# Attention scores two key tiles ahead, in three PSUM banks, with the projections in one

## The edit

Scores are issued two key tiles ahead and rotate through banks 0, 1 and 4. All projection units use bank 5. The unit that spreads the shift uses pb0 in place of bank 4. The matmuls at the end of a quarter stay in bank 4.

```diff
--- before.py
+++ after.py
@@ -951,8 +951,8 @@
             WS = A["WQS"] if which == "q" else A["WKS"]
             OUT = Q2 if which == "q" else K2
             nbs = slice(nb * 512, (nb + 1) * 512)
-            bank = b_.ps[4 + nb % 2]
-            b_.wait("t", b_.ps_free[4 + nb % 2])
+            bank = b_.ps[5]
+            b_.wait("t", b_.ps_free[5])
             b_.wait("t", st["dq", h] if which == "q" else st["dk", h])
             for icx in range(IC):
                 if par == 0:
@@ -968,7 +968,7 @@
             b_.wait("v", tk_mm)
             tk_ev = b_.sig("v", E["v"].tensor_copy(out=OUT[rb, nbs], in_=bank[rb, :]))
             st["pe", h, which, nb] = tk_ev
-            b_.ps_free[4 + nb % 2] = tk_ev
+            b_.ps_free[5] = tk_ev
 
         def u_stab(j, nb):
             SRC = Q2 if j == 0 else K2
@@ -1008,15 +1008,15 @@
                                                     op=ALU.add))
             tk_m = b_.seq("v", E["v"].tensor_scalar(out=ms, in0=ms, scalar1=-0.0625,
                                                     scalar2=None, op0=ALU.mult))
-            bank = b_.ps[4]
-            b_.wait("t", b_.ps_free[4])
+            bank = b_.pb[0][:].bitcast(F32)
+            b_.wait("t", b_.pb_free[0])
             b_.wait("t", tk_m)
             tk_bc = b_.sig("t", E["t"].matmul(bank[:, 0:1], A["ONESRF"][:], ms,
                                               start=True, stop=True))
             b_.wait("v", tk_bc)
             st["negm"][h] = b_.sig("v", E["v"].tensor_copy(out=A["NEGM"][:, par:par + 1],
                                                            in_=bank[:, 0:1]))
-            b_.ps_free[4] = st["negm"][h]
+            b_.pb_free[0] = st["negm"][h]
 
         for which in ("q", "k"):
             for nb in range(4):
@@ -1047,9 +1047,11 @@
             tk_av = {}
             tk_sc = {}
 
+            SCB = (0, 1, 4)
+
             def emit_scores(kt):
-                sb_ = b_.ps[kt % 2]
-                b_.wait("t", b_.ps_free[kt % 2])
+                sb_ = b_.ps[SCB[kt % 3]]
+                b_.wait("t", b_.ps_free[SCB[kt % 3]])
                 if par == 0:
                     tk_sc[kt] = b_.sig("t", E["t"].matmul(sb_[:], K2[rb, ts(kt)], Q2[rb, qqs],
                                                           start=True, stop=True))
@@ -1059,17 +1061,18 @@
                                                           tile_position=(64, 0)))
 
             emit_scores(0)
+            emit_scores(1)
             for kt in range(NT):
-                if kt + 1 < NT:
-                    emit_scores(kt + 1)
+                if kt + 2 < NT:
+                    emit_scores(kt + 2)
                 b_.waits("s", [tk_sc[kt], tk_negm])
                 if kt >= 4:
                     b_.wait("s", tk_av[kt - 4])
-                tk_e = b_.sig("s", E["s"].activation(out=ATTS[kt % 4], in_=b_.ps[kt % 2][:],
+                tk_e = b_.sig("s", E["s"].activation(out=ATTS[kt % 4], in_=b_.ps[SCB[kt % 3]][:],
                                                      func=AF.Exp, scale=0.125,
                                                      bias=A["NEGM"][:, par:par + 1]))
                 tk_exp[kt] = tk_e
-                b_.ps_free[kt % 2] = tk_e
+                b_.ps_free[SCB[kt % 3]] = tk_e
                 b_.wait("t", tk_e)
                 tk_av[kt] = b_.sig("t", E["t"].matmul(av[0:65, :], V[:, kt, 65 * h:65 * h + 65],
                                                       ATTS[kt % 4],
```

## What the kernel has to compute

```python
q = (x @ Wq).reshape(B, N, H, Dh)
k = (x @ Wk).reshape(B, N, H, Dh)
v = (x @ Wv).reshape(B, N, H, Dh)
scores = jnp.einsum('bqhd,bkhd->bhqk', q, k) * Dh ** (-0.5)
attn = jax.nn.softmax(scores, axis=-1)
std_out = jnp.einsum('bhqk,bkhd->bqhd', attn, v).reshape(B, N, D)
```

## Where the time went without the edit

| | us |
|---|---|
| measured, median of 2 runs | 13478.97 (13413.6 to 13544.35) |
| the profiled execution, its own time | 13318.93 |
| its span, slowest core (all cores 13258.0 to 13317.2) | 13317.2 |
| TensorE matmul busy | 9331.4 (70%) |
| VectorE busy | 3890.5 (29%) |
| ScalarE busy | 2687.4 (20%) |
| exp of the scores (L1068), 2048 of 687 ns | 1387.5 |
| value matmuls (L1074), 2048 | 1191.8 |
| score matmuls (L1054 and L1057), 2048 | 1130.0 |
| reciprocals (L1080), 128 of 3354 ns | 429.3 |
| heads of the two batches, first to last exp start | 1935.5 to 10125.6, with other stages between |

### Its profile

One profiled execution on the slowest core, in us unless ns is written; L12 is line 12 of the kernel. 1 busy time (PEld: TensorE's weight loads), 2 busy tenths in 40 slices (PEclk: granted clock), 3 DMA queues, 4 the chain that ended last, 5 costly groups with the idle time before them and its releaser, 6 DMA issues.

```text
span 13317.2 us, 104852 instructions; the slowest of 8 cores (13258.0 to 13317.2 us)
## 1 busy us (share of the span) xinstructions
PE 9331.4 (70%) x33373; PEld 3245.5 (24%) x33373; DVE 3890.5 (29%) x7924; ACT 2687.4 (20%) x4311; POOL 1145.2 (9%) x2011
## 2 busy tenths in 40 slices
PE   1079667777779649653797966777777965965388
PEld 1033211111123223211333322111112322321133
DVE  1033123333233430354203313333333332045310
ACT  0010203333330111221111021333332011122111
POOL 0100000000000003200240010000000000410023
PEclk6588666566669859875898976666566976977589
DMA  7510430000000004200242062000000000410024
GB/s 131 139 67 19 69 54 3 2 3 3 5 16 32 18 10 130 68 16 11 73 125 82 20 86 37 3 3 2 3 5 16 32 18 28 125 57 14 12 86 137
DMA packets 315939, 586.64 MB, mean 44 GB/s; under 512 B 116436, under 2 KB 200596, under 8 KB 308248
## 3 DMA queue, kind: packets, MB, share of 16 engines
q0 software_dynamic: 279728, 499.76, 16.8%
q1 hardware_dynamic: 35688, 80.19, 1.8%
HBM read 655.55 MB, written 63.05 MB: 54 GB/s over the span
## 4 chain that ended last, share of the span: by engine, by line
PE 58%; DVE 14%; DMA 13%; issue 7%; ACT 6%; DVEq 1%; POOL 0%; ACTq 0%; SPq 0%; POOLq 0%; PEld 0%; PEldq 0%
PE ps L640 7%; PE ps L1074 7%; PE ps L642 7%; PE ps L1487 6%; DMA LNXP<-w2hp_scr 4%; PE ps L1057 3%; PE ps L1054 3%; DVE DPOOL L1080 3%; PE ps L1507 3%; DMA LNXP<-L_attn_Wt 3%; ACT SCR L1068 2%; PE ps L962 2%; PE ps L959 2%; DVE LNXP L1599 2%; PE ps L1086 2%
## 5 line engine op out<-in xcount | busy, mean ns | idle before, releaser
L1068 ACT ACTIVATE SCR<-ps,NEGM 128x512 bf16<-128x512 f32 x2048 | 1387.5, 687 | 2436.6 <-PE ps L1057 1244.0
L640 PE MATMUL ps<-SCRB,LNXT 128*128 128x512 bf16 x4096 | 1589.5, 388 | 22.4 <-DVE G L612 22.4
L642 PE MATMUL ps<-SCRB,LNXT 128*128 128x512 bf16 x4096 | 1584.1, 387 | 0.0
L1074 PE MATMUL ps<-SCR,LNXP 128*65 128x512 bf16 x2048 | 1191.8, 582 | 173.0 <-ACT SCR L1068 171.5
L1507 PE MATMUL ps<-LNXP,SCRB 128*128 128x512 bf16 x4096 | 983.7, 381 | 147.2 <-DMA LNXP<-w2hp_scr 103.0
L1487 PE MATMUL ps<-LNXT,LNXP 128*128 128x512 bf16 x4096 | 893.0, 379 | 15.0 <-DMA LNXP<-w1pk_scr 14.6
L535 ACT ACTIVATE SCR<-X 128x1024 bf16<-128x1024 f32 x192 | 202.8, 1056 | 3166.7 <-DVEq L95 1884.3
L652 DVE SCALAR_TENSOR_TENSOR X<-ps,G,X 128x512 f32<-128x512 f32 x512 | 384.2, 750 | 1438.7 <-PE ps L646 1438.7
L1080 DVE RECIPROCAL DPOOL<-ps 1x512 f32<-1x512 f32 x128 | 429.3, 3354 | 1111.6 <-PE ps L1074 1108.0
L1493 ACT ACTIVATE SCRB<-ps,B1HC 128x512 bf16<-128x512 f32 x512 | 351.9, 687 | 1873.0 <-PE ps L1487 1873.0
L1518 DVE SCALAR_TENSOR_TENSOR X<-ps,MASK,X 128x512 f32<-128x512 f32 x128 | 87.2, 744 | 1987.1 <-PE ps L1515 1987.1
(11 more groups left out here) (360 smaller groups left out, 8862.5 us busy)
## 6 DMA issues: line engine op xcount, KB each, us to landing
LNXP<-w1pk_scr POOLq DMA_DIRECT2D x512, 256.0 KB, 3.0
LNXP<-w2hp_scr POOLq DMA_DIRECT2D x1024, 128.0 KB, 2.4
SCRB<-wet_scr POOLq DMA_DIRECT2D x32, 2048.0 KB, 7.5
LNXP<-L_attn_Wt POOLq DMA_DIRECT2D x128, 512.0 KB, 6.5
SCRB<-L_ffn_We POOLq DMA_DIRECT2D x8, 2048.0 KB, 24.1
wet_scr<-SCRB SPq DMA_DIRECT2D x8, 2048.0 KB, 10.8
X<-L_attn_x SPq DMA_DIRECT2D x8, 2048.0 KB, 18.8
LNXP<-inwt_scr POOLq DMA_DIRECT2D x64, 256.0 KB, 2.9
```

The lines of the kernel that those rows point to most:

```text
L640: E["t"].matmul(b_.ps[bk0][:], LNXT[:, icx, ts(t)], we[:, icx, 0:512], start=(icx == 0), stop=False)
L642: E["t"].matmul(b_.ps[bk1][:], LNXT[:, icx, ts(t)], we[:, icx, 512:1024], start=(icx == 0), stop=False)
L1068: tk_e = b_.sig("s", E["s"].activation(out=ATTS[kt % 4], in_=b_.ps[kt % 2][:], func=AF.Exp, scale=0.125, bias=A["NEGM"][:, par:par + 1]))
L1074: tk_av[kt] = b_.sig("t", E["t"].matmul(av[0:65, :], V[:, kt, 65 * h:65 * h + 65], ATTS[kt % 4], start=(kt == 0), stop=(kt == NT - 1)))
```

## Expected

TensorE was taken to set the pace in the heads at the low clock; 160 to 171 us of removed waits less 13 us gave some 150, counted as 145, for 13,335 us, range 13,230 to 13,440 us.

## Measured

The kernel now needs 1.9% less time.

| | before | after |
|---|---|---|
| device time, median | 13,528.56 us (10 runs, 13,337.42 to 13,608.2) | 13,250.41 us (11 runs, 13,128.58 to 13,829.25) |
| ratio | | 0.981 (95% interval 0.9752 to 0.9867) |
| span of the slowest core, profiled | 13,317.2 us | 13,132.6 us |
| mean span of the 8 cores, profiled | 13,296.1 us | 13,110.2 us |

The kernel is 1.9% faster, 1.3 to 2.5% by the interval. In some executions one or both dies run at a lower clock, whatever the kernel; the ratio leaves out those that are clearly disturbed, the medians do not.

A forecast was written before the change was run, and what follows sets the result against it.

The forecast's parts named there:

- The main cause: Attention heads: value matmuls waiting for their exp, 171.5 us in 432 waits, which scores two tiles ahead can remove.
- The sum for the heads: Attention heads: 128 quarters at 0.86 us are 110 us, 176 other waits at 0.28 us are 50 us; 160 to 171 us saved.
- In the loop one projection bank suffices: Projections inside the heads' loop: the 0.68 us copy fits between two units, so a single bank causes no wait.
- The step on bank 4: Quarter start: the tail's copy frees bank 4 at 2511.57 us, just as TensorE reaches the third score; no delay.
- The cost ahead of the first head: Eight projections before the first head: each waits about 0.95 us for the previous copy, seven times in two batches, 13 us lost.
- The forecast size, 1.1%: Whole kernel: some 150 us saved, counted as 145, giving 13,335 us; chance of within 2% 0.89.
- the quarter with projections, denser now, is granted the low clock: Heads: pair with projection takes 5.6 us, not 3.47; 470 us lost, about 13,800 us; chance of over 2% slower 0.04.
- the low-clock quarters are lifted to 2.4 GHz: Heads' low-clock quarters: would pay over 2%, not expected as the reciprocal's pause stays; chance of over 2% faster 0.07.

## Looking back

### Why the prediction was right in its cause and short of the measured size

**The main cause is the one that was named.** TensorE takes its matmuls in order, and a value matmul that waited for its exp held up everything behind it: 171.5 us in 432 waits before, 3.5 us in 5 after. The attention heads of the two batches took 3,825 us before and 3,665 us after, within 4 us on all eight cores, so 160 us came out of them. With the three score banks and the single projection bank but the scores only one tile ahead, 170.8 us of waits were back and the heads took 1,912 and 1,915 us: the depth is what matters. With the depth alone, in two banks, the heads took 1,858 and 1,857 us: 109 us come from the depth and 51 us from the third score bank on top of it (with the move to a single projection bank that frees it), which lets a quarter's third score go before the first exp is done. On the dies whose clock did not dip (a mean of 0.731 or more on all four cores), the whole kernel spanned 13,263 us before, 13,152 us with the depth alone, 13,280 us with the banks alone and 13,114 us with both (medians).

The Trainium skill says the same of the order, in "TensorE: Matmul & The Clock Gate", section "Part 2: What happens when you issue a matmul": weight loads may be pulled ahead, but matmuls stay in program order. The trace of before agrees: the eight projection matmuls that needed no exp started at 2563.81 us, behind a value matmul that had waited 0.60 us.

```profile
2563.51 0.38 PE L1074 MATMUL ps<-SCR,LNXP 128*65 128x512 bf16 x1 [0.60 <-ACT SCR L1068]
2563.81 1.91 PE L959 MATMUL ps<-LNXT,POOLC 128*64 128x512 bf16 x8
```

**The sum for the heads (160 us) came out, by terms that were off in both directions.** The prediction added 0.86 us for each of 128 quarters (a wait of 0.50 us at the start, 0.36 us at the end) and 0.28 us for each of 176 waits inside the quarters with projections. These figures are the idle times of the timeline, which count from the modelled end of the matmul before, 0.60 to 0.63 us after its start at the low clock, while matmuls that wait for nothing start about 0.55 us apart. The lost time is read from starts: before, the first value matmul started 1.13 us after the second score and the last one 1.00 us after the one before it, in place of 0.55 us each, 1.03 us for a quarter instead of 0.86 us. The plain quarter fell by 1.09 us. In the projection quarter a round of two pairs and a projection fell by 0.32 us, from 3.47 to 3.15 us, and the waits at its ends were 0.56 and 0.60 us, but a new wait (below) took part of it back, and the quarter fell by 2.49 us where the prediction's terms give about 2.5 us. Against that, the quarter with the norm units (the ones that find the largest squared norms of q and k) fell by 0.39 us and not by 0.86 us, because its end hangs on VectorE; the timeline of after shows it:

```profile
2529.64 0.58 PE L989 MATMUL pb<-DPOOL,ONESB 64*1 64x512 bf16 x1 [0.71 <-DVE DPOOL L982]
2530.32 0.68 DVE L999 TENSOR_REDUCE TMPS<-pb 1x1 f32<-1x512 f32 x1 [0.83 <-PE pb L989]
2531.11 0.15 DVE L1000 TENSOR_TENSOR TMPS<-TMPS 1x1 f32<-1x1 f32 x1
2531.36 3.35 DVE L1083 RECIPROCAL DPOOL<-ps 1x512 f32<-1x512 f32 x1
```

The last value matmul was done at about 2528.9 us, but the reciprocal stands behind the last norm unit in VectorE's queue and starts at 2531.36 us. Time taken from TensorE before that point becomes a wait of 0.71 us for VectorE. The prediction gave all 128 quarters the same saving; that step was wrong for 30 of them. That the sum still met the 160 us is in part luck: the errors cancel.

**"In the loop one projection bank suffices" failed, by a small amount.** It was argued from a round with two pairs between projections. The last projection of a quarter has only the last two value matmuls before it and waits 0.39 us for VectorE to copy out the projection before it, in 30 quarters, about 12 us in all. With the scores only one tile ahead, in the same banks, none of the projections in the loop waited.

**The step on bank 4 held.** The prediction let the third score into bank 4 just as the copy at the end of the quarter before frees it. It does not hold up the first value matmul, which starts 1.53 us after the first score as before.

**The cost ahead of the first head was mis-sized.** The prediction took 13 us for the eight projections ahead of the first head, each of which but the first now waits for the copy of the one before: seven waits of 0.95 us in each of two batches. Before, the stretch took 15.7 to 16.6 us on the eight cores, after the change 23.1 to 25.2 us: 8.5 us more per batch on the mean, 17 us in all. The 160 us of the heads less these 17 us are 143 us. A wait written 0.94 us sets the next matmul 1.10 us later, since it starts 1.32 us behind the last matmul of the projection before instead of 0.22 us; seven of them are 7.7 us. The rest goes with the clock: in most cases the second projection too took 3.5 to 3.6 us, at 1.2 GHz, and not the 1.89 us of the later ones, where before the second took 2.1 to 2.9 us. With the two banks put back for these projections alone, the stretch took 15.7 to 16.6 us again (19 us in the first batch of two cores, whose clock had dipped), and the whole kernel, on the dies without a dip, 15 us less.

**The forecast size, 1.1%, was too small for the measured 1.9%, whose interval of 1.3 to 2.5% it lies outside; the 13,335 us lay in the range that was given, above the measured 13,250 us.** The step that failed is the base. The 145 us were taken from 13,479 us, the median of two runs. The same kernel took 13,275 to 13,278 us in three of seven later runs, and 13,275 - 145 = 13,130 us is what the changed kernel took in its four fastest (13,129 to 13,134 us). Between such runs the change is worth 142 us, 1.1%. Where the span and clock of each core are on record, the dies without a dip spanned 13,250 to 13,273 us before (9 dies) and 13,110 to 13,127 us after (13 dies), 149 us or 1.1% between the medians. The kernel before's other times lie higher, and its profiles show dips of the granted clock in a stage that the change doesn't touch: in the first, two cores had a clock of 0.81 to 0.83 for 220 us of expert matmuls and two others 0.88 for the 200 us behind them, where these four had 0.98 to 1.00 in the profile of the changed kernel; a second profile of the same kernel before had no such dip, 0.96 to 1.00, and a mean span 33 us shorter. Kernels with changed heads showed dips too, down to 0.81 over 400 us. That the dips come and go between executions of one kernel, and that 1.1% is left without them, is shown; that they make up all of the difference between 1.1 and 1.9% is argued, since the single cores of the ten timed runs of the kernel before behind the 1.9% are not on record.

**The two rivals by the clock did not come.** One was that the quarter with projections, denser now, is granted the low clock and loses 470 us; the other that the low-clock quarters are lifted to 2.4 GHz. The rounds of the projection quarter kept 2.4 GHz although TensorE has no gaps in them now (granted 1.00; over the whole quarter 0.82 after and 0.83 before), and the plain quarters stayed at 1.2 GHz (0.50), with the pause for the reciprocal ahead of each still there: 4.13 us of idle time before the matmul that waits for it.

### What to carry to other kernels

Where one in-order engine feeds a second and then waits for it, look first at the ends of each short loop and at the places where other work is pushed in: a deeper lookahead pays there even if the steady state is bound by the first engine and gains nothing. Price such a wait from start to start, not by the idle column, and ask for each loop whether another engine's queue ends it. When a change is worth about 1%, compare stage by stage and core by core: the heads agreed within 4 us over eight cores here, while whole runs of one kernel differed by up to 5% (13,129 to 13,829 us).

### What the runs showed of the hardware

The granted clock has a value between its two levels that lasts. In the profile of the kernel with the depth alone it was 0.81 to 0.82 on cores 0 and 1 in two neighbouring stretches of 220 and 200 us in which TensorE was busy nearly throughout (0.81 also in single pieces of 10 us), while cores 2 and 3 of the same die had 1.00 in the same program and stage. The expert matmuls of 512 columns then started 0.26 us apart, against 0.22 us at 1.00. The Trainium skill, in "TensorE: Matmul & The Clock Gate", section "Seeing it yourself", describes a peak-current limit of 13/16 of the clock (81.2%) for a whole die when three of its cores run dense matmuls. The level agrees with the 0.81 measured; its reach doesn't, since here two cores of a die had it and two had not.

Score and value matmuls in turn, with 64 and 128 rows of weights, start 0.53 to 0.57 us apart at the low clock, and like ones after each other 0.40 to 0.43 us; at the high clock it is 0.32 to 0.34 us, where eight projection matmuls of one shape take 1.91 us. About 0.1 us per change of kind is lost at either clock. None of the runs separates what causes it.
